# Cross attention: both norms applied by ScalarE, the offset worked out by VectorE and GpSimd

## The diff under test

`norm_end` leaves VectorE. VectorE negates the mean in place, GpSimd multiplies it by the inverse root (`offset`), and ScalarE writes x * rstd + offset in one activation for each norm: xn between `take_attnT` and `take_xnT`, x2 just ahead of `take_x2T`. `rstd_ready` now follows the offset. The declarations of the new buffers and semaphores, and VectorE's calls whose arguments alone change, are left out of the diff below.

```diff
@@ ScalarE
+            def apply_norm(k, n, dst, src, ready):
+                act.wait_ge(rstd_ready[k], n + 1)
+                act.activation(dst, src, ACT.Identity, bias=offset[k][:], scale=rstd[k][:]).then_inc(ready, 1)
+
+            def apply_norm_x(t, n):
+                if due(n - 1):
+                    act.wait_ge(xnT_mm, n - 1)
+                apply_norm(0, n, xn[:, t % 2, :], xt[:, t, :], xn_ready)
+
+            def apply_norm_1(t, n):
+                apply_norm(1, n, x2[:, t, :], x1[:, t, :], x2_ready)
...
                     if behind(first, t, 1):
                         take_attnT(n - 1)
                     if not (last and t == T - 1):
+                        apply_norm_x((t + 1) % T, n + 1)
                         take_xnT((t + 1) % T, n + 1)
...
                             act.copy(VW[:, 2 * k:2 * k + 2, :].rearrange("p m d -> p (m d)"), src).then_inc(vw_sb, 1)
                     if behind(first, t, 2):
+                        apply_norm_1((t - 2) % T, n - 2)
                         take_x2T((t - 2) % T, n - 2, b)
...
+            apply_norm_x(0, 0)
             take_xnT(0, 0)
             in_order(act, steps)
             take_attnT(B * T - 1)
+            apply_norm_1(T - 2, B * T - 2)
             take_x2T(T - 2, B * T - 2, B - 1)
+            apply_norm_1(T - 1, B * T - 1)
...
@@ GpSimd
             def inverse_root(k, n):
                 pool.wait_ge(var_ready[k], n + 1)
-                pool.tensor_tensor(rstd[k][:], var_eps[k][:], minus_half[:], ALU.pow).then_inc(rstd_ready[k], 1)
+                if due(n):
+                    pool.wait_ge((xn_ready, x2_ready)[k], n)
+                pool.tensor_tensor(rstd[k][:], var_eps[k][:], minus_half[:], ALU.pow).then_inc(root_ready[k], 1)
+                pool.wait_ge(root_ready[k], n + 1)
+                pool.tensor_tensor(offset[k][:], mv[k][:, 0:1], rstd[k][:], ALU.mult).then_inc(rstd_ready[k], 1)
...
@@ VectorE
-            def norm_begin(k, src):
+            def norm_begin(k, n, src):
                 step(dve.bn_stats(stats[k][:], src))
+                if due(n):
+                    dve.wait_ge(rstd_ready[k], n)
                 dve.memset(spare[:], 0.0)
                 step(dve.bn_aggr(mv[k][:], stats[k][:]))
+                step(dve.tensor_scalar(mv[k][:, 0:1], mv[k][:, 0:1], -1.0, None, ALU.mult))
                 dve.tensor_scalar(var_eps[k][:], mv[k][:, 1:2], EPS, None, ALU.add).then_inc(var_ready[k], 1)
 
-            def norm_end(k, n, dst, src, ready):
-                dve.wait_ge(rstd_ready[k], n + 1)
-                dve.tensor_scalar(dst, src, mv[k][:, 0:1], rstd[k][:], ALU.subtract, ALU.mult).then_inc(ready, 1)
-                dve.wait_ge(ready, n + 1)
...
                     if behind(first, t, 2):
                         finish_begin((t - 2) % T, n - 2, b if t >= 2 else b - 1)
-                    if ahead:
-                        norm_x_end((t + 1) % T, n + 1)
                     a, src = largest(t, n)
                     shift(a, src)
-                    if behind(first, t, 2):
-                        finish_end((t - 2) % T, n - 2)
...
```

More of the change, by code:

```diff
@@ L107, in stage_a @@
         rstd = [sb("rstd_x", [P, 1]), sb("rstd_1", [P, 1])]
+        offset = [sb("offset_x", [P, 1]), sb("offset_1", [P, 1])]
         spare = sb("spare_a", [P, 1])
@@ L131, in stage_a @@
         var_ready = [sem("a_var_x_ready"), sem("a_var_1_ready")]
+        root_ready = [sem("a_root_x_ready"), sem("a_root_1_ready")]
         rstd_ready = [sem("a_rstd_x_ready"), sem("a_rstd_1_ready")]
@@ L475, in step, with norm_x_begin @@
                 dve.wait_ge(dve_step, start[0] + count[0])
-            def norm_begin(k, src):
+            def norm_begin(k, n, src):
                 step(dve.bn_stats(stats[k][:], src))
+                if due(n):
+                    dve.wait_ge(rstd_ready[k], n)
                 dve.memset(spare[:], 0.0)
                 step(dve.bn_aggr(mv[k][:], stats[k][:]))
+                step(dve.tensor_scalar(mv[k][:, 0:1], mv[k][:, 0:1], -1.0, None, ALU.mult))
                 dve.tensor_scalar(var_eps[k][:], mv[k][:, 1:2], EPS, None, ALU.add).then_inc(var_ready[k], 1)
-            def norm_end(k, n, dst, src, ready):
-                dve.wait_ge(rstd_ready[k], n + 1)
-                dve.tensor_scalar(dst, src, mv[k][:, 0:1], rstd[k][:], ALU.subtract, ALU.mult).then_inc(ready, 1)
-                dve.wait_ge(ready, n + 1)
-            def norm_x_begin(t, bn):
-                dve.wait_ge(x_in[t], bn * DMA + DMA)
[L490 to L495, removed]
+            def norm_x_begin(t, n, bn):
+                dve.wait_ge(x_in[t], bn * DMA + DMA)
+                norm_begin(0, n, xt[:, t, :])
             def largest(t, n):
@@ L530, in finish_begin @@
                 dve.wait_ge(x1_ready, n + 1)
-                norm_begin(1, x1[:, t, :])
-            def finish_end(t, n):
-                norm_end(1, n, x2[:, t, :], x1[:, t, :], x2_ready)
+                norm_begin(1, n, x1[:, t, :])
             def column_sums(bm):
@@ L548, in steps @@
                     if ahead:
-                        norm_x_begin((t + 1) % T, b if t + 1 < T else b + 1)
+                        norm_x_begin((t + 1) % T, n + 1, b if t + 1 < T else b + 1)
                     if behind(first, t, 2):
                         finish_begin((t - 2) % T, n - 2, b if t >= 2 else b - 1)
-                    if ahead:
-                        norm_x_end((t + 1) % T, n + 1)
                     a, src = largest(t, n)
                     shift(a, src)
-                    if behind(first, t, 2):
-                        finish_end((t - 2) % T, n - 2)
                     if last and t == T - 1:
@@ L569, in steps @@
                     start[0], count[0] = outside + (B - 3) * LOOP_STEPS, 0
-            LOOP_STEPS = T * 6 + 2
-            norm_x_begin(0, 0)
-            norm_x_end(0, 0)
+            LOOP_STEPS = T * 8 + 2
+            norm_x_begin(0, 0, 0)
             in_order(dve, steps)
@@ L577, in vector @@
             experts.reduce_max(0, 2)
-            finish_end(T - 2, B * T - 2)
             experts.reduce_max(0, 3)
@@ L584, in vector @@
             experts.reduce_max(0, 6)
-            finish_end(T - 1, B * T - 1)
             experts.take_v(-1, 1, 0)
```

## What the kernel has to compute

```python
def _layernorm(x, axis=-1, eps=1e-05):
    m = jnp.mean(x, axis=axis, keepdims=True)
    v = jnp.var(x, axis=axis, keepdims=True)
    return (x - m) / jnp.sqrt(v + eps)
...
x = x + _L0_xattn_ref(_layernorm(x, axis=-1), ctx_1024, ctx_1024, W_q, W_k, W_v, W_o)
x = x + _L0_ffn_ref(_layernorm(x, axis=-1), ...)
```

## The kernel as it stood

| what | value |
|---|---|
| time, median of 3 | 1928.78 us (1925.92 to 1934.01) |
| profiled execution, its own time | 1932.53 us |
| profiled execution, span | 1930.8 us |
| PE, DVE, ACT, POOL busy | 1699.8, 1310.2, 998.5, 635.1 us |

### Its profile

One profiled execution on the slowest core, in us unless ns is written; L12 is line 12 of the kernel. 1 busy time (PEld: TensorE's weight loads), 2 busy tenths in 40 slices (PEclk: granted clock), 3 DMA queues, 4 the chain that ended last, 5 costly groups with the idle time before them and its releaser, 6 DMA issues.

```text
span 1930.8 us, 29263 instructions
## 1 busy us (share of the span) xinstructions
PE 1699.8 (88%) x10064; PEld 1016.3 (53%) x10064; DVE 1310.2 (68%) x2262; ACT 998.5 (52%) x1540; POOL 635.1 (33%) x596
## 2 busy tenths in 40 slices
PE   6888888858799899999999998989999998999857
PEld 1455555534246555555646465655555564645436
DVE  0577778756476767777686767677676867686624
ACT  3343343323456655665656565556656564655532
POOL 0244444541033323333323333233333232333224
PEclk9999999977799999999999999999999999999987
DMA  3244445564465655557555657555565556563330
GB/s 80 74 161 172 166 163 181 204 137 133 109 165 130 179 130 149 144 135 177 129 144 146 175 121 189 129 150 136 138 172 136 146 146 158 122 179 90 125 111 16
DMA packets 150696, 272.61 MB, mean 141 GB/s; under 512 B 26916, under 2 KB 65956, under 8 KB 148388
## 3 DMA queue, kind: packets, MB, share of 16 engines
q1 hardware_dynamic: 150564, 270.91, 52.3%
HBM read 164.41 MB, written 46.66 MB: 109 GB/s over the span
## 4 chain that ended last, share of the span: by engine, by line
PE 49%; DVE 16%; issue 12%; DMA 9%; POOL 6%; ACT 4%; SPq 3%; POOLq 0%; DVEq 0%; ACTq 0%
PE b_shared L1191 10%; PE b_shared L1207 10%; PE b_o L1153 7%; PE b_st L1138 7%; DVE neg_max L1499 6%; PE b_max L1118 5%; DMA z_turned<-o_raw 4%; DMA stack<-shift 2%; POOL w_parts L439 2%; PE b_shared L1166 2%; PE a_bank L229 2%; DMA z_scratch<-rz_turned 1%; PE b_shared L1095 1%; DVE r L1506 1%; DVE stats_b L1502 1%
## 5 line engine op out<-in xcount | busy, mean ns | idle before, releaser
L1499 DVE TENSOR_REDUCE neg_max<-b_max 128x2 f32<-128x1024 f32 x512 | 626.6, 1224 | 311.1 <-PE b_max L1118 306.4
L1333 ACT ACTIVATE prob_b<-b_st 128x1024 f32<-128x1024 f32 x512 | 526.1, 1027 | 468.3 <-PE b_st L1138 467.2
L1118 PE MATMUL b_max<-stack 48*128 48x512 f32 x1024 | 235.4, 455 | 60.8 <-DVE neg_max L1499 50.2
L1153 PE MATMUL b_o<-prob_b,v_aug 128*32 128x512 f32 x2048 | 280.0, 619 | 0.1
L1138 PE MATMUL b_st<-stack 49*128 49x512 f32 x1024 | 260.9, 505 | 19.2 <-ACT prob_b L1333 9.6
L1383 POOL TENSOR_TENSOR rstd_b<-var_eps_b,minus_half 128x1 f32<-128x1 f32 x128 | 91.1, 712 | 554.0 <-DVE var_eps_b L1505 554.0
L1376 POOL TENSOR_TENSOR hid_parts<-hid_full,hid_parts 128x512 fp32r<-128x512 f32 x128 | 168.9, 1320 | 184.3 <-ACT hid_full L1320 184.3
L1138 PEld LDWEIGHTS b_st<-stack 49*128 49x128 f32 x1024 | 98.4, 187 | 235.6 <-ACT prob_b L1333 109.2
L1207 PE MATMUL b_shared<-w,hid_parts 128*128 128x256 f32 x1536 | 205.0, 289 | 0.2 <-ACT hid_full L1320 0.2
L1207 PEld LDWEIGHTS b_shared<-w,hid_parts 128*128 128x128 f32 x1536 | 193.4, 196 | 14.9 <-issue 14.5
L1118 PEld LDWEIGHTS b_max<-stack 48*128 48x128 f32 x1024 | 99.9, 191 | 122.2 <-DVE neg_max L1499 96.9
(11 more groups left out here) (122 smaller groups left out, 2124.5 us busy)
## 6 DMA issues: line engine op xcount, KB each, us to landing
w_a<-w_scratch SPq DMA_DIRECT2D x32, 1024.0 KB, 5.8
stack<-qk_parts SPq DMA_DIRECT2D x256, 128.0 KB, 4.6
w<-w_scratch SPq DMA_DIRECT2D x64, 512.0 KB, 5.3
w_scratch<-w_parts SPq DMA_DIRECT2D x48, 512.0 KB, 3.8
stack<-qk_parts SPq DMA_DIRECT2D x256, 64.0 KB, 4.2
w_b<-w_scratch SPq DMA_DIRECT2D x16, 1024.0 KB, 6.4
w_full<-in_w_all SPq DMA_DIRECT2D x48, 256.0 KB, 3.8
rows<-in_rows SPq DMA_DIRECT2D x16, 768.0 KB, 5.3
```

Of the source, the lines that this page charges most:

```text
L1118: last = pe.matmul(max_banks[:, k, :], q_stack[stack_rows(h, 0), h // 2, qc * P:(qc + 1) * P], k_stack[stack_rows(h, 0), h // 2, :], start ...
L1153: last = pe.matmul(o_bank[32 * j:32 * j + 32, :], v_aug[:, odd, kc, first:first + VW], prob[:, (s - 1 + j // 2) % RING, j % 2, :], start=( ...
L1333: act.activation(prob[:, s % RING, :, :].rearrange("p n q -> p (n q)"), st_banks[:].rearrange("p n q -> p (n q)"), ACT.Exp).then_inc(prob_ ...
L1499: dve.tensor_reduce(neg_max[:, g, qc, half:HG:2], max_banks[:], X, ALU.max, negate=True).then_inc(max_done, 1)
```

## Forecast, written ahead of the run

Most cross-attention tiles were taken as bound by a loop across engines, a batch's first tile by TensorE. First tiles' 10 us plus 1.5 us for tiles behind weight pieces gave 11.5 us on 1928.78: 1940 us, range 1929 to 1950.

## Timing with the edit

The edit cost 0.61% of the run time.

The changed kernel takes 1944.32 us (median of 12 runs) beside 1933.51 us for the kernel before in the same comparison: a ratio of 1.0061, 95% interval 1.0040 to 1.0081. One of the 12 runs, of 1987.00 us at a granted clock of 0.82 instead of about 0.95, was in a slow state and is left out of the ratio. The profiled execution took 1943.53 us, its span 1941.8 us, 11.0 us more than before.

What follows compares the result with a forecast made beforehand.

Steps and rivals of the forecast that it cites:

- First tile: Cross-attention, first tile of a batch: TensorE is the limit and loses about 1.45 us, in seven of eight batches, 10 us.
- 0.55 for xn: First tile of a batch: TensorE already waits 0.68 us for xn; GpSimd's multiply adds about 0.55 us.
- 0.89 for x2: First tile, between VW's last copy and the next scores: applying x2 on ScalarE, 0.45 us, then TensorE's turn of x2, 0.44.
- The sum: Whole kernel: 10 us from first tiles plus 1.5 us from tiles behind weight pieces, 11.5 us on 1928.78.
- The tiles behind weight pieces: Cross-attention, two tiles behind the other weight pieces: lose about 0.1 us each net of the earlier maximum, 1.5 us more.
- The rival named in the forecast: Tiles behind weight pieces (24 of 32): maximum not waiting for xn gives up to 0.75 us; 1922 us, no separate chance.

## Review

### Why the prediction came out as it did

The cause of the slowdown is the place of x2's pass in ScalarE's order (x2 is the second norm's rows, VW the values times the output weights). In a batch's first tile the pass stands behind ScalarE's four copies of VW out of PSUM, the last of which ends only after TensorE's last VW product. So TensorE waits 1.18 us for x2, and the scores behind that wait sometimes run at half the clock. With that pass alone moved ahead of the copies the kernel took 1928.75 us, 0.9977 of the kernel before, instead of 1.0061. With x2 alone on ScalarE, still behind the copies, the six batches from the second VW to the last took 268.41 us, beside 267.78 with both norms there and 261.59 before.

- The forecast was 1940 us, or 11.5 us more than before; measured were 1944.32 us beside 1933.51, by the ratio 11.8 us. The mechanism was forecast: TensorE limits the first tile, xn (the first norm's rows) comes later there, and x2's pass and transpose come to stand between the last copy and the next scores. That the size agrees is in good part luck, as misses cancelled.
- First tile: 1.45 us were forecast, 0.55 for xn and 0.89 for x2. From the transpose ahead of the tile to the one at its end took 13.50 us before (274.11 to 287.61) and 14.61 after (234.20 to 248.81): 1.11 us. Both terms were mis-sized. The wait for xn grew by 0.45 us: GpSimd's multiply, taken to cost as much as the root, 0.55 us, takes 0.19, but ScalarE's pass, taken to cost no more than VectorE's, takes 0.60 where VectorE's took 0.41. Behind the last copy 0.66 us was lost (6.82 instead of 6.16 from VW's first product to the transpose at the tile's end): x2's pass takes 0.59 to 0.60 us, not 0.45, but the scores start 0.27 us after x2's transpose (246.82 to 247.09), not 0.44.
- The clock was not in the forecast. In three of the seven batches from the second on the scores right after the wait took 3.2 to 3.5 us instead of 1.88, and that tile lost 2.8 us (16.31 against 13.50). The sum went wrong here: the term for the first tile holds at full clock only.
- The tiles behind weight pieces were forecast to lose 0.1 us each, two a batch. They gained: the batch grew by 0.44 us at full clock (43.57 against 43.13), so the three tiles other than the first gained 0.67 together. The rival named in the forecast, a shorter loop since the maximum no longer waits for xn, was real but smaller than the loss. The gain comes with xn: VectorE's waits for xn's root, 23.1 us between 136 and 394 us before, are gone; with xn alone moved these three tiles took 28.85 us instead of 29.63, with x2 alone moved 29.60. With both moved and x2 ahead of the copies the gain shows unhidden: 42.67 us a batch, 0.46 under the kernel before.
- Added up over seven batches, as an estimate from these figures: 7.8 us for the first tiles and 5.1 for the slow scores, less 4.7 for the other tiles, 8.2 us. The profiled executions show 7.3 us at the expert stage's first product with the values (470.71 beside 463.41), where the forecast had all 11.5. The rest came later: by the third reciprocal of the expert stage the distance was 10.5 us (597.00 beside 586.52), with a mean granted clock of 0.87 against 0.95 between 520 and 620 us. That part was not isolated, its cause stays open, and single executions differ by some us.
- A new wait that the forecast missed, VectorE's for the x tile, 21.9 us between 136 and 394 us, isn't the main cause: with the load started earlier that wait was gone and the batches kept their 43.55 and 45.0 us.

The Trainium skill, "ScalarE: Activation LUTs", section "What ACT_TABLE_LOAD costs", gives an ACTIVATE 186 ns and 0.833 ns a column, and about 93 ns for each per-partition pointer operand. For 256 columns with scale and bias as pointers that is an estimate of 585 ns; the trace agrees, with means of 590 ns for x2 and 601 ns for xn.

### What to carry to other kernels

Before work is moved to a less busy engine, look at what stands ahead of it in that engine's order: here a pass of 0.6 us behind a copy that itself waits for the limiting engine cost that stretch of the batch 0.66 us, and 2.36 where the clock fell, while the same pass ahead of the copies cost it nothing (6.16 us, as before). Move the work and choose its slot in one step. In a stage limited by one loop, work out separately the tile that another engine limits.

### What the runs showed of the hardware

In three of seven batches a TensorE wait of 1.18 us behind VW's products was followed by scores at half the clock: 3.46 us for four matmuls instead of 1.88, with a granted clock of 0.55 of full from 290.30 to 294.10 us, so for most of it 1.2 instead of 2.4 GHz. After the same wait in the other four batches they ran at full clock (1.88 us at 247.09). With the wait gone no first tile from the second batch on showed it. So where the clock fell the wait cost about 1.7 us more than its own length (1.58 at the scores, 0.15 at the transpose, 0.59 instead of 0.44 us). The Trainium skill, "TensorE: Matmul & The Clock Gate", section "What's actually happening", puts it so: "the default state is throttled, and activity releases the throttle". The slow scores here agree, in that they follow a wait, but the wait alone didn't decide it, and what did stays open.

GpSimd's multiply of 128x1 took 0.19 us and its power 0.55 us: at the same shape the operation alone made a difference of 0.36 us.
